# Metaformer block on one core: the loop body's orders on VectorE, ScalarE and GpSimd rearranged

**Profile.** The page is one execution under the profiler, slowest core; times in us unless marked ns, Lnnn a source line. Parts: engine busy times, 40 slices in busy tenths (PEclk is TensorE's granted clock), DMA queues, the critical chain, the costliest instruction groups (busy, mean ns, idle before and its releaser), DMA issues.

```text
span 389.0 us, 9485 instructions
## 1 busy us (share of the span) xinstructions
PE 358.5 (92%) x3208; PEld 170.1 (44%) x3208; DVE 308.3 (79%) x644; ACT 262.2 (67%) x368; POOL 270.7 (70%) x277
## 2 busy tenths in 40 slices
PE   6697699889989898989989898989989899999996
PEld 6586343434444343534444343534444343433334
DVE  2257959998989989898989989898878878778644
ACT  1345768496877859596877858596877866767550
POOL 5678349778687778868687778869686656673532
PEclk9989999999999999999999999999999999999999
DMA  3994054181908173552709073551809073739391
GB/s 67 148 224 89 2 121 102 32 189 40 210 4 210 39 180 64 119 127 65 181 3 233 11 174 71 119 127 47 203 13 234 5 166 82 174 76 220 83 216 28
DMA packets 44445, 43.74 MB, mean 112 GB/s; under 512 B 32128, under 2 KB 36224, under 8 KB 44416
## 3 DMA queue, kind: packets, MB, share of 16 engines
q1 hardware_dynamic: 43232, 43.08, 50.2%
q10 hardware_dynamic: 1184, 0.30, 0.3%
HBM read 38.64 MB, written 4.72 MB: 111 GB/s over the span
## 4 chain that ended last, share of the span: by engine, by line
PE 55%; ACT 15%; DVE 13%; issue 9%; POOL 2%; DMA 2%; SPq 1%; DVEq 1%; ACTq 0%; POOLq 0%
PE ps_h L937 19%; PE ps_y L937 19%; PE za L937 10%; ACT h L444 7%; DVE gy L772 4%; ACT L468 4%; ACT L444 2%; PE zb L1031 2%; DMA resid<-in_x 2%; DVE resid L697 2%; ACT sq L437 1%; PE zb L995 1%; PE zb L937 1%; DVE s_sq L581 1%; POOL rstd L321 1%
## 5 line engine op out<-in xcount | busy, mean ns | idle before, releaser
L444 ACT ACTIVATE h<-ps_h,b_col 128x1024 f32<-128x1024 f32 x128 | 139.4, 1111 | 73.3 <-PE ps_h L937 73.1
L360 POOL TENSOR_TENSOR acc<-acc,gy 128x512 f32<-128x512 f32 x93 | 116.9, 1277 | 39.2 <-DVE gy L772 38.5
L937 PE MATMUL ps_y<-h,w_sb 128*64 128x512 f32 x504 | 122.4, 606 | 10.3 <-DVE gy L772 9.7
L937 PE MATMUL ps_h<-x2t,w_sb 64*128 64x512 f32 x512 | 128.8, 619 | 1.7 <-ACT h L444 1.7
L772 DVE SCALAR_TENSOR_TENSOR gy<-ps_y,b_col,cw_all 128x1024 f32<-128x1024 f32 x47 | 59.7, 1271 | 31.8 <-PE ps_y L937 20.8
L937 PEld LDWEIGHTS ps_h<-x2t,w_sb 64*128 64x128 f32 x512 | 42.9, 185 | 74.9 <-issue 40.2
L321 POOL TENSOR_TENSOR rstd<-s_sq,minus_half 128x8 f32<-128x8 f32 x32 | 52.6, 1646 | 25.9 <-DVE s_sq L581 25.9
L937 PEld LDWEIGHTS ps_y<-h,w_sb 128*64 128x64 f32 x504 | 32.5, 137 | 61.1 <-issue 47.9
L314 POOL TENSOR_TENSOR xc<-resid,mean 128x512 f32<-128x512 f32 x32 | 33.4, 1042 | 4.9 <-POOL mean L310 3.7
L576 DVE TENSOR_REDUCE s_sum<-resid 128x8 f32<-128x512 f32 (+1 forms) x32 | 21.8, 681 | 14.6 <-DMA resid<-in_x 8.4
L581 DVE TENSOR_REDUCE s_sq<-sq 128x8 f32<-128x520 f32 x32 | 21.9, 688 | 9.2 <-ACT sq L437 9.1
(11 more groups left out here) (94 smaller groups left out, 473.9 us busy)
## 6 DMA issues: line engine op xcount, KB each, us to landing
cw_all<-cw_rows SPq DMA_DIRECT2D x128, 256.0 KB, 5.7
out<-resid SPq DMA_DIRECT2D x15, 256.0 KB, 6.7
cw_rows<-cw_t SPq DMA_DIRECT2D x64, 8.0 KB, 1.5
w_sb<-in_L_ffn_W SPq DMA_DIRECT2D x3, 256.0 KB
resid<-in_x SPq DMA_DIRECT2D x1, 512.0 KB, 6.9
resid<-in_x SPq DMA_DIRECT2D x1, 256.0 KB, 4.2
resid<-in_x ACTq DMA_DIRECT2D x1, 256.0 KB, 4.6
out<-resid SPq DMA_DIRECT2D x2, 128.0 KB, 2.0
```

Of the source, the lines that this page charges most:

```text
L360: pool.tensor_tensor(acc[img.par][:, at], acc[img.par][:, at], gy[:, pair % 2, at], ALU.add)\
L444: nc.scalar.activation(h[:, slot, :], ps_h[:, slot % 2, :], ACT.Gelu, bias=b1_col[:, e:e + 1])\
L937: return nc.tensor.matmul(*args, start=True, stop=True)
```

**Old kernel.**

| | before |
|---|---|
| time, median of 3 runs | 390.31 us (388.52 to 390.69) |
| the profiled execution's own time | 390.75 us |
| its span | 389.0 us |
| TensorE (PE) busy | 358.5 us, 92% |
| VectorE (DVE) busy | 308.3 us, 79% |
| GpSimd (POOL) busy | 270.7 us, 70% |
| ScalarE (ACT) busy | 262.2 us, 67% |

**Reference program.**

```python
x = x + _L0_conv_ref(_ln_c(x), Wq, bq, Wk, bk, Wv, bv)
t = _to_tokens(x)
t = t + _L0_ffn_ref(_ln_t(t), gate_w, gate_b, W1, b1, W2, b2)

# attention of a row
scores = jnp.einsum('bhwd,bhvd->bhwv', q, k)
attn = jax.nn.softmax(scores, axis=-1)
out = jnp.einsum('bhwv,bhvc->bhwc', attn, v)

# mixture of experts
logits = xf @ gate_w + gate_b
probs = jax.nn.softmax(logits, axis=-1)
top2_vals, top2_idx = jax.lax.top_k(probs, 2)
cw = zeros((N, Ee)).at[arange(N)[:, None], top2_idx].add(top2_vals)
h = jax.nn.gelu(xf @ w1 + bb1, approximate=False)   # for each expert
y = h @ w2 + bb2
acc = acc + we[:, None] * y
```

**Change tried.** Three engines' orders in the loop body change; no instruction is added or taken away, and TensorE's and the DMA queue's orders stay.

- GpSimd: the probabilities come before the centering of image `n`, and the bias addition directly behind that centering instead of last.
- ScalarE: hidden 3, the two exponentials and then the copy of the first norm (it was copy, hidden 3, exponentials); the square of image `n` comes last, behind queries and keys (it stood between hidden 6 and 7).
- VectorE: the gate's transpose first and its logits ahead of the score shift; score sum and inverse ahead of `weighted(c, 0)`; the y additions by bank: both of bank 0 early, then the second choice of the gate, then `weighted(c, 1)`, and both of bank 1 behind it (all four stood before it).

```diff
--- before.py
+++ after.py
@@ -362,23 +362,22 @@
 
             def body(base, off):
                 n, a, s, z, c, before = (Img(base, off + d) for d in (5, 4, 3, 2, 0, -1))
-
                 if before.exists():
                     pair_added(before, 2)
                 if a.exists():
                     inverse_root(0, a)
-
-                if a.exists():
                     first_norm(a)
+
                 if before.exists():
                     pair_added(before, 3)
-
                 if z.exists():
                     center(1, z)
+                if s.exists():
+                    probabilities(s)
+
                 if n.exists():
                     center(0, n)
-                if s.exists():
-                    probabilities(s)
+                    bias(n)
                 if z.exists():
                     inverse_root(1, z)
 
@@ -386,8 +385,6 @@
                     second_norm(z)
                 if c.exists():
                     pair_added(c, 1)
-                if n.exists():
-                    bias(n)
 
             i0, i1, i2, i3, i4, i5 = (Img(0, m) for m in range(6))
             center(0, i0)
@@ -484,7 +481,6 @@
 
             def body(base, off):
                 n, a, s, z, b, c = (Img(base, off + d) for d in (5, 4, 3, 2, 1, 0))
-
                 if c.exists():
                     hidden(c, 0)
                     hidden(c, 1)
@@ -495,14 +491,13 @@
 
                 if c.exists():
                     hidden(c, 2)
-                if a.exists():
-                    first_norm_copied(a)
-                if c.exists():
                     hidden(c, 3)
                 if s.exists():
                     score_exp(s)
                 if b.exists():
                     gate_exps(b)
+                if a.exists():
+                    first_norm_copied(a)
 
                 if c.exists():
                     hidden(c, 4)
@@ -513,12 +508,11 @@
 
                 if c.exists():
                     hidden(c, 6)
-                if n.exists():
-                    square(0, n)
-                if c.exists():
                     hidden(c, 7)
                 if a.exists():
                     queries_and_keys(a)
+                if n.exists():
+                    square(0, n)
 
             i0, i1, i2, i3, i4, i5 = (Img(0, m) for m in range(6))
             square(0, i0)
@@ -784,14 +778,15 @@
                 elif before.exists():
                     weighted(before, 3)
 
+                if b.exists():
+                    gate_turned(b)
                 if s.exists():
                     score_max(s)
                 if b.exists():
-                    gate_turned(b)
+                    gate_logits(b)
                 if s.exists():
                     score_shift(s)
                 if b.exists():
-                    gate_logits(b)
                     gate_max(b)
                     gate_shift(b)
                     first_ranks(b)
@@ -803,41 +798,43 @@
                     second_sum(z)
                 if b.exists():
                     first_choice(b)
-                    without_first(b)
-                    rest_maximum(b)
-                if c.exists():
-                    weighted(c, 0)
-
                 if s.exists():
                     score_sum(s)
                 if b.exists():
-                    second_all(b)
+                    without_first(b)
                 if s.exists():
                     score_inverse(s)
                 if b.exists():
+                    rest_maximum(b)
+                if c.exists():
+                    weighted(c, 0)
+
+                if b.exists():
+                    second_all(b)
+                if y.exists() and not is_last(y):
+                    output_first(y, 0)
+                if y.exists() and not is_last(y):
+                    output_second(y, 0)
+                if b.exists():
                     second_ranks(b)
-                    second_rank(b)
                 if z.exists():
                     norm_squares(1, z)
                 if b.exists():
+                    second_rank(b)
                     second_choice(b)
                     both_choices(b)
                 if is_last(y):
                     output_folded(y, 0)
                     output_folded(y, 1)
-                if y.exists() and not is_last(y):
-                    output_first(y, 0)
+                if c.exists():
+                    weighted(c, 1)
+
                 if y.exists() and not is_last(y):
                     output_first(y, 1)
-                if y.exists() and not is_last(y):
-                    output_second(y, 0)
+                if b.exists():
+                    gate_weights(b)
                 if y.exists() and not is_last(y):
                     output_second(y, 1)
-                if c.exists():
-                    weighted(c, 1)
-
-                if b.exists():
-                    gate_weights(b)
                 if s.exists():
                     probs_by_key(s)
                 if b.exists():
```

More of the change, by code:

```diff
@@ L805, in body @@
                     first_choice(b)
+                if s.exists():
+                    score_sum(s)
+                if b.exists():
                     without_first(b)
+                if s.exists():
+                    score_inverse(s)
+                if b.exists():
                     rest_maximum(b)
@@ L809, in body @@
                     weighted(c, 0)
-                if s.exists():
-                    score_sum(s)
                 if b.exists():
                     second_all(b)
-                if s.exists():
-                    score_inverse(s)
+                if y.exists() and not is_last(y):
+                    output_first(y, 0)
+                if y.exists() and not is_last(y):
+                    output_second(y, 0)
                 if b.exists():
                     second_ranks(b)
-                    second_rank(b)
                 if z.exists():
```

**Outcome.** Faster: a run takes 2.7% less time than it did.

| | before | after |
|---|---|---|
| time, median | 390.28 us (4 runs) | 379.35 us (378.17 to 380.13, 4 runs) |
| ratio after to before | | 0.9726, 95% interval 0.9686 to 0.9766 |
| span of the profiled execution | 389.0 us | 376.4 us |
| nine loop periods, weighting 0 of image 1 to weighting 0 of image 10 | 80.47 to 276.50: 21.78 us each | 78.17 to 264.18: 20.67 us each |

The changed kernel is 10.9 us faster. Nine periods shrank by 10.0 us together, 1.11 us each. The spans of the two profiles differ by 12.6 us, but 2.0 of these arise before the first weighting (58.60 against 56.60 us), in the opening, whose code is the same in both; over all the profiles of this case this point lies between 56.60 and 58.71 us. The rest of this document speaks of periods.

A forecast was written before the change was run, and what follows sets the result against it. TensorE, busy about 20.8 us of each 21.84 us period, was taken to wait mainly for VectorE's weighting of pair 1. Net 0.5 to 0.7 us in 11 to 14 periods, about 8 of 390.3 us, gave 382.5 us, range 378.5 to 388.

The forecast's parts named there:

- this hole of 0.88 us: Before pair 2, TensorE waits until VectorE has weighted pair 1; 0.88 us a period, 9.7 us over the run, should close.
- its 1.3 us: On VectorE, weighting 1 would end about 1.3 us earlier, through moved additions and an idle wait removed.
- two additions that go behind weighting 1: On VectorE, two of the four y additions go behind the weighting of pair 1, about 0.7 us.
- VectorE's idle 0.62 us: VectorE's wait for ScalarE's square behind gelu h4; with h4 and square about 1 us earlier, the 0.62 us go.
- what would be given back: Losses at the o product, weighting 0 and pair 3 against the closed hole; net gain 0.5 to 0.7 us per period.
- The new hole at the o product: Gate_turned and gate_logits precede the score shift, 0.7 us more before the o product; new hole of about 0.3 us.
- Score sum ahead of weighting 0: Score sum and inverse (0.6 us) precede weighting 0, for which pair 1 waits; it should still end just in time.
- Additions ahead of weighting 2: The two moved additions stand before weighting 2, which pair 3 needs; cost 0 to 0.2 us.
- its order would slow VectorE: GpSimd's reordered bias addition and centering may slow VectorE's operations beside them; no size given.
- The way to the other side: VectorE true limit (19.3 us busy of 21.8), 0.5 us holes at o product and pair 1: 392.5 us; slower 0.04.

**Why the prediction was right, and where its size was off.**

- **Main cause.** TensorE waited in every period for VectorE's weighting of pair 1 before it could start pair 2, since both use the single buffer `ps_y`. The forecast said that this hole of 0.88 us (9.7 us over the run) would close. It did: 0.5 us are left of 9.7. TensorE stood idle for 9.1 us of 195 us of the loop before and for 0.2 us of 185 us after, with the same work and the same clock. The way from weighting 0 to weighting 1 on VectorE went from 5.84 to 4.37 us; 1.3 us had been forecast, 1.47 came.
- **The same size, partly by other steps.** The forecast built its 1.3 us from two additions that go behind weighting 1 (0.7 us) and from VectorE's idle 0.62 us before its sum over the squares. The additions did give 0.7 us. The idle time went, but 0.36 us of another came: the first y addition now waits for TensorE's transpose of y. The rest came from two things that the forecast did not count here: the score sum and inverse also left this way (0.45 us between starts), and the marking of the second choice (`top_all`, 64 elements a partition) took 0.21 us instead of 0.78, since it no longer ran beside GpSimd's centering (before: 256.42, beside 256.07 to 257.11). Against it, a later step of the choice grew by 0.3 us beside the bias addition. That 1.3 and 1.47 us lie so close is partly luck.
- **Which orders do it.** It takes ScalarE's and VectorE's together. With ScalarE's order alone the kernel took 382.62 us (7.6 us faster than 390.24): the square is early, and the hole of 0.88 us shrinks to 0.67 and 0.41 us in turn. With VectorE's order alone it took 393.98 us, slower than before: the score sum ahead of weighting 0 then waits 22.3 us in 13 places for exponentials, and TensorE waits 14.9 us for weighting 0. With both of them and GpSimd's old order it took 378.60 us, the same as the full change (379.35 us). With the two y additions of bank 1 alone put back ahead of weighting 1 in the changed kernel, TensorE waited for weighted pairs for 5.3 us over the run again and the kernel took 386.72 us.
- **The mis-sized term: what would be given back.** The forecast was 0.5 to 0.7 us a period, as a closed hole less a new one of 0.3 us at the o product and 0 to 0.2 us before pair 3; 0.88 us less these terms is in fact 0.4 to 0.6 us. Measured were 1.11 us a period, and only 0.12 us were given back. The new hole at the o product did not open: hidden product 2 to o product took 1.92 us before (248.25 to 250.17) and 1.92 us after (237.66 to 239.58). The logits, now ahead of the score shift, took 0.20 us instead of 0.69, because they ran before GpSimd's norm operation (238.69 against 239.18) where they used to run beside it (249.61 in 249.18 to 250.22). I had carried the contended 0.69 us to a place where nothing contends. The gate's transpose, which the forecast counted in, stood ahead of the shift before the change too. The hole that was forecast does open when the logits meet that norm operation: with the two additions put back they took 1.01 us in one period, and TensorE stood idle 0.56 us before the o product. How much such a meeting costs was seen with GpSimd's order changed alone: a VectorE operation of 0.22 us (`chosen`, the sum of the gate's two choices) lasted 1.21 us beside GpSimd's bias addition and ended with it. The Trainium skill, page "SBUF — State Buffer", section "SBUF: two separate sides", says that VectorE and GpSimd share a pair of ports under an exclusive lock, which a VectorE operation with two SBUF inputs needs only against a GpSimd operation that reads SBUF. By that rule `chosen` (two SBUF inputs) must wait and the y additions (one input in PSUM) need not; beside the bias addition the traces agree, 1.21 us instead of 0.22 for `chosen`, and 0.42 us for a y addition inside another bias addition (255.12, in 254.83 to 256.11, with the two additions of bank 1 put back), as ever. The same section has the operation that starts first hold the ports for the whole instruction. That does not fit the inverse root (8 elements a partition, shown with 1.65 us): `chosen` started 0.08 us after it and took 0.23 us in the kernel before (259.18, beside 259.10 to 260.75), and it was so in every period of that loop. The measurement decides: GpSimd's operations over 512 elements a partition hold these VectorE operations up here, the inverse root does not.
- **A second gain that the forecast left out.** The q and k product also waited, for the last y addition of bank 0: from hidden product 6 to this product TensorE took 2.17 us before (258.37 to 260.54) and 1.92 us after (247.78 to 249.70). So 0.25 us a period came on top of the 0.95 us between this product and pair 2 (1.52 us before, 0.57 us after). The early square is enough for it: with ScalarE's order alone and the additions left where they were, this way also took 1.92 us (231.60 to 233.52).
- **Score sum ahead of weighting 0.** The forecast was 0.6 us more before weighting 0, absorbed. In fact the way from weighting 3 to weighting 0 became shorter, 6.97 us after 7.35 us, though two operations were added to it, for two reasons that its timeline shows: from the first of the gate and score operations to the gate's shift it took 1.85 us (248.74 to 250.59) and takes 1.23 us now (238.15 to 239.38), the logits' contention being gone; and from the second sum to weighting 0, where the two were added, it grew only from 1.43 to 1.70 us (253.46 to 254.89, 242.22 to 243.92). This holds only with ScalarE's early exponentials beside it.
- **Additions ahead of weighting 2.** The way from weighting 1 to weighting 2, with the two additions in it, grew by 1.18 us (4.70 to 5.88), more than the 0.7 us forecast, because the product of choice and exponentials (`chosen_exp`) now ran beside GpSimd's norm operation and took 0.76 us instead of 0.22 (229.36, beside 229.00 to 230.04). But pair 3 still started 5.37 us after pair 2, before 5.30 us: 0.07 us, within the 0 to 0.2 us of the forecast, with no room left (weighting 2 ended at 234.82, pair 3 started at 234.88).
- **GpSimd.** The forecast feared that its order would slow VectorE. Alone it did: the kernel took 400.91 us, 10.7 us more, with TensorE's q and k product waiting 8.0 us in 9 places for the delayed y additions. In the full change the bias addition still runs beside `top` of the second choice (0.51 to 0.67 us instead of 0.22), and this is hidden, because TensorE, not VectorE, now sets the period. It shows no gain either: 378.60 us without it, 379.35 us with it.
- **At the end.** The last image's broadcast gate weights came late and cost it 2.6 us (VectorE idle 4.93 us before its weighting 0 at 360.44, for a transfer), of which 1.4 came back; the forecast had no such term. These transfers start from `cw_t`, the transposed weights, which VectorE finished making 8.2 us after the weighting 0 of the image before (350.94 after 342.71), where it was 6.9 us (363.35 after 356.48); the rest lies in the transfers that broadcast them, whose start slipped from 9.7 to 12.7 us behind that weighting (366.21 and 355.42); what held these up is not shown.
- **The way to the other side** was VectorE as the true limit, with new holes of 0.5 us at the o product and before pair 1. VectorE's order alone showed half of it: TensorE waited 14.9 us before pair 1 (up to 1.8 us a time), but only 2.2 us for the score shift, as against 1.4 us before. And the cause was not VectorE's own work but its wait for ScalarE's late exponentials (22.3 us). With ScalarE's part of the change beside it these holes did not open.

What stays open: how the gain of VectorE's part divides between the moved additions of bank 1 and its other moves. ScalarE's order with the additions by bank alone took 381.81 us, but with single runs from 379.08 to 384.00 us. ScalarE's two moves, the copy behind the exponentials and the square of the new image to the end, were not taken apart either; that it is the earlier square of the second norm that counts is read from the traces (the gelu ahead of it comes 1.00 us earlier, VectorE's wait for it 9.1 us over the run before, 1.5 us after).

**What to carry to other kernels.**

In a pipeline of engines with fixed orders, find the wait of the bottleneck engine that recurs in every period, and walk back on the engine that ends it: each operation ahead of the awaited one that nobody needs so soon can go behind it, and each wait on that way (here for a square on ScalarE) counts as much as an operation. Reorderings of several engines do not add up: the three parts alone made -7.6, +3.7 and +10.7 us, all together -10.9 us, so judge a part inside the whole and by what else must come early for it. When a VectorE operation with two SBUF inputs moves, take its uncontended duration, and look in the timeline at what GpSimd runs at the new place: here the GpSimd operations over 512 elements a partition held it up.

**What was not expected of the hardware.**

- One contended VectorE operation of 64 elements a partition costs about as much as the GpSimd operation beside it: `chosen` 1.21 us instead of 0.22 us beside a bias addition of 1.26 us. One such meeting a period is most of what made the kernel 2.6% slower.
- Small shifts decide who meets whom. With the two y additions of bank 1 (0.8 us) put back ahead of weighting 1, the logits met GpSimd's norm operation in one period (1.01 us) and missed it in the next (0.21 us), where a later step of the gate (`rest`) met the centering instead (1.07 us, otherwise 0.21).
- With GpSimd's order alone, where TensorE waits more, the granted clock averaged 0.93 in two of six periods, and these took 23.4 us instead of 22.8 to 23.2. In each of the two, pair 2's product lasted 3.61 or 3.57 us instead of 1.94 us; TensorE had waited 1.04 us before its q and k product and 0.88 us before this one. A mean of 0.93 is a mix of the full level, 2.4 GHz, and the lower one, 1.2 GHz: from 248 to 251 us the granted clock was 0.50. In other periods of the same run nearly the same waits (1.02 and 0.88 us) passed at the full clock, and so did the holes of 0.88 us of the kernel before; so why it fell in these two is not shown. Two periods of this run (stretch, its length, busy time of PE, PEld, DVE, ACT, POOL, granted clock):

```profile
216.90:239.70 22.80, 20.92 (x196) 9.21 (x192) 19.58 (x41) 16.40 (x24) 16.97 (x17) 1.00 0.48 110
239.70:263.10 23.40, 21.48 (x190) 9.10 (x188) 18.85 (x40) 15.48 (x23) 17.21 (x17) 0.93 0.46 109
```
